# State space layer: one table set, GpSimd in softplus, last step and outputs by halves of the channels

## The diff under test

Softplus runs by halves of the channels: B and C's product stands between the two delta products, one table set with both exponential and logarithm is loaded ahead of all, and GpSimd does one subtraction of each half. The last of the 16 steps has its product with C on VectorE, half by half behind each scan; the gate and the output products follow by halves, and the two short products of the token tail are one. The addition of `ln_b` goes from VectorE to GpSimd. Left out below: semaphores `xt_pad` and `ffn1_out`, which are taken away elsewhere.

```diff
@@ -828,7 +827,8 @@
 
             for m in range(KD):
                 from_xt([PS[:, 4 + 2 * m + h, 0:TH] for h in range(2)], lambda k: wdt_s[:, k, 128 * m:128 * (m + 1)], "dt_psum")
-            from_xt([PS[0:2 * NS, h, 0:TH] for h in range(2)], lambda k: wx_s[:, k, D:D + 2 * NS], "bc_psum")
+                if m == 0:
+                    from_xt([PS[0:2 * NS, h, 0:TH] for h in range(2)], lambda k: wx_s[:, k, D:D + 2 * NS], "bc_psum")
             for m in range(2 * KD):
                 if m == 1:
                     pe.wait_ge(sem("bc_rows"), 2)
@@ -840,17 +840,43 @@
             pe.wait_ge(sem("diag_ready"), 1)
             for i, (d, ts, acc) in enumerate(Y_PARTS):
                 mm(acc, diagD[:, d, :], xs[:, d, ts], i < 3, False)
+
+            def y_main(n, d):
+                return mm(PS[:, d, 0:Y_CUT], ident[:, :], hC[:, n, d, 0:Y_CUT], False, False)
+
+            def y_tails(n):
+                return mm(PS[:, 2, 0:KD * (T - Y_CUT)].rearrange("p (k t) -> p k t", k=KD), ident[:, :],
+                          hC[:, n, :, Y_CUT:T], False, False)
+
             pe.sem_inc(sem("hc_read"), 2)
             keep_warm(3)
-            with pe.Fori(0, NS // 2) as i:
+            def y_products(n):
+                for d in range(KD):
+                    y_main(n, d)
+                y_tails(n).then_inc(sem("hc_read"), 1)
+
+            with pe.Fori(0, NS // 2 - 1) as i:
                 for n in range(2):
                     pe.wait_ge(sem("hc_done"), 2 * i + (n + 3))
-                    for d, ts, acc in Y_PARTS:
-                        last = mm(acc, ident[:, :], hC[:, n, d, ts], False, False)
-                    last.then_inc(sem("hc_read"), 1)
-            idle_products(7)
-            pe.wait_ge(sem("ys_ready"), 1)
-            token_products("attn1", lambda k, j: ys[:, k, tsl(j)], KD, lambda k: wout_s[:, k, :])
+                    y_products(n)
+            pe.wait_ge(sem("hc_done"), NS + 1)
+            y_products(0)
+            for d in range(KD):
+                pe.wait_ge(sem("hc_last"), d + 1)
+                y_main(1, d).then_inc(sem("hc_read"), 1)
+            y_tails(1).then_inc(sem("hc_read"), 1)
+            for k in range(KD):
+                if k == 0:
+                    idle_products(2)
+                pe.wait_ge(sem("ys_ready"), k + 1)
+                for j in range(NT - 1):
+                    last = mm(TM(j), ys[:, k, tsl(j)], wout_s[:, k, :], k == 0 and j % 2 == 0, k == KD - 1)
+                    if k == KD - 1:
+                        last.then_inc(sem("tm_ready"), 1)
+            pe.wait_ge(sem("ys_ready"), KD + 1)
+            for k in range(KD):
+                last = mm(TM(NT - 1), ys[:, k, tsl(NT - 1)], wout_s[:, k, :], k == 0, k == KD - 1)
+            last.then_inc(sem("tm_ready"), 1)
 
 
             keep_warm(12, root=7)
@@ -1197,29 +1223,36 @@
 
 
             xt_copy("attn1")
+            nc.scalar.preload_act_table_set("natural_log_exp_and_others")
             nc.scalar.activation(A_s[:, :, :], colv[:, COL["A_log"]:COL["A_log"] + KD * NS]
-                                 .rearrange("p (k n) -> p k n", k=KD), ACT.Exp).then_inc(sem("A_exp"), 1)
-            for m in range(KD):
+                                 .rearrange("p (k n) -> p k n", k=KD), ACT.Exp)
+
+            def dt_exp(m):
                 act.wait_ge(sem("dt_psum"), m + 1)
                 nc.scalar.activation(hs_[:, 1, m].rearrange("p (h t) -> p h t", h=2), PS[:, 4 + 2 * m:6 + 2 * m, 0:TH], ACT.Abs,
                                      bias=col("b_dt", m)).then_inc(sem("dt_abs"), 1)
                 act.wait_ge(sem("dt_abs"), m + 1)
                 nc.scalar.activation(hs_[:, 0, m], hs_[:, 1, m], ACT.Exp, scale=-1.0).then_inc(sem("dt_e"), 1)
 
+            def dt_log(m):
+                act.wait_ge(sem("dt_u"), m + 1)
+                nc.scalar.activation(dBx[:, 1, m], dBx[:, 0, m], ACT.Ln).then_inc(sem("dt_ln"), 1)
+
+            def xz_copy(m):
+                act.wait_ge(sem("xz_psum"), m + 1)
+                dst = xs[:, m, :] if m < 2 else zs[:, m - 2, :]
+                nc.scalar.activation(dst.rearrange("p (h t) -> p h t", h=2), XZ_PS(m), ACT.Copy).then_inc(sem("xz_read"), 1)
+
+            dt_exp(0)
             act.wait_ge(sem("bc_psum"), 1)
             for h in range(2):
                 nc.scalar.activation(bc_s[0:2 * NS, TH * h:TH * (h + 1)], PS[0:2 * NS, h, 0:TH], ACT.Copy)\
                     .then_inc(sem("bc_rows"), 1)
-
-            def xz_copy(m):
-                act.wait_ge(sem("xz_psum"), m + 1)
-                dst = xs[:, m, :] if m < 2 else zs[:, m - 2, :]
-                nc.scalar.activation(dst.rearrange("p (h t) -> p h t", h=2), XZ_PS(m), ACT.Copy).then_inc(sem("xz_read"), 1)
-
-            for m in range(KD):
-                act.wait_ge(sem("dt_u"), m + 1)
-                nc.scalar.activation(dBx[:, 1, m], dBx[:, 0, m], ACT.Ln).then_inc(sem("dt_ln"), 1)
-                xz_copy(m)
+            dt_log(0)
+            dt_exp(1)
+            xz_copy(0)
+            dt_log(1)
+            xz_copy(1)
             act.wait_ge(sem("A_ready"), 1)
             act.wait_ge(sem("dA_zero"), KD)
@@ -1406,15 +1439,26 @@
             dispatch("ffn0", 1)
             collect("ffn0", 1)
 
+            for m in range(KD):
+                pool.wait_ge(sem("dt_rest"), m + 1)
+                nc.gpsimd.tensor_tensor(dl[:, m], dr[:, m], hs_[:, 0, m], ALU.subtract).then_inc(sem("dt_part"), 1)
+
+            def outputs(i, n):
+                pool.wait_ge(sem("scan_half"), 8 * i + (2 * n + 4))
+                pool.wait_ge(sem("hc_read"), 4 * i + (n + 1))
+                pool.wait_ge(sem(f"C{n}"), 16 * i + 16)
+                return nc.gpsimd.tensor_tensor(hC[:, n % 2, :, :], hs_[:, n % 2, :, :],
+                                               bcC[:, n:n + 1, :].to_broadcast([128, KD, T]), ALU.mult)
+
             pool.sem_inc(sem("hc_done"), 2)
-            with pool.Fori(0, NS // 4) as i:
+            with pool.Fori(0, NS // 4 - 1) as i:
                 for n in range(4):
-                    pool.wait_ge(sem("scan_half"), 8 * i + (2 * n + 4))
-                    pool.wait_ge(sem("hc_read"), 4 * i + (n + 1))
-                    pool.wait_ge(sem(f"C{n}"), 16 * i + 16)
-                    nc.gpsimd.tensor_tensor(hC[:, n % 2, :, :], hs_[:, n % 2, :, :],
-                                            bcC[:, n:n + 1, :].to_broadcast([128, KD, T]), ALU.mult)\
-                        .then_inc(sem("hc_done"), 1)
+                    outputs(i, n).then_inc(sem("hc_done"), 1)
+            for n in range(3):
+                outputs(NS // 4 - 1, n).then_inc(sem("hc_done"), 1)
+            for j in range(NT):
+                ins = nc.gpsimd.tensor_tensor(tile(H, j), tile(H, j), row("ln_b")[0:TILE_N[j]], ALU.add)
+            ins.then_inc(sem("ln_b_added"), 1)
 
             for e in range(E1):
                 for q, (j, n) in enumerate(PAIRS):
@@ -1732,9 +1775,9 @@
             all_stats(H)
             layer_norm_h()
 
-            def normed_residual(tm0, scale_row, shift_row):
-
-                for j in range(NT):
+            def normed_residual(tm0, scale_row, shift_row, shifted=None):
+
+                for j in range(NT if shift_row else 0):
                     mark(v.tensor_tensor(tile(H, j), tile(H, j), row(shift_row)[0:TILE_N[j]], ALU.add))
                 for q in range(len(PAIRS)):
                     tile_in(tm0, 2 * q)
@@ -1746,6 +1789,8 @@
                     mark(v.scalar_tensor_tensor(tile(TMP, j), tile(TMP, j), tile(mv, j)[:, 0:1], row(scale_row)[0:TILE_N[j]],
                                                 ALU.subtract, ALU.mult))
                 join()
+                if shifted:
+                    dve.wait_ge(sem(shifted), 1)
                 for j in range(NT):
                     mark(v.scalar_tensor_tensor(tile(H, j), tile(TMP, j), tile(rs, j)[:, 3:4], tile(H, j), ALU.mult, ALU.add))
                 all_stats(H)
@@ -1831,27 +1876,41 @@
 
 
             ee, u, ln_u = hs_[:, 0], dBx[:, 0], dBx[:, 1]
-            for m in range(KD):
+
+            def dt_relu(m):
                 dve.wait_ge(sem("dt_abs"), m + 1)
-                v.tensor_scalar(dr[:, m, :].rearrange("p (h t) -> p h t", h=2), PS[:, 4 + 2 * m:6 + 2 * m, 0:TH],
-                                col("b_dt", m), 0.0, ALU.add, ALU.max).then_inc(sem("dt_relu"), 1)
+                mark(v.tensor_scalar(dr[:, m, :].rearrange("p (h t) -> p h t", h=2), PS[:, 4 + 2 * m:6 + 2 * m, 0:TH],
+                                     col("b_dt", m), 0.0, ALU.add, ALU.max))
+
+            def dt_rest(m):
                 dve.wait_ge(sem("dt_e"), m + 1)
                 v.tensor_scalar(u[:, m], ee[:, m], 1.0, None, ALU.add).then_inc(sem("dt_u"), 1)
                 dve.wait_ge(sem("dt_u"), m + 1)
-                link(v.scalar_tensor_tensor(ee[:, m], u[:, m], 1.0, ee[:, m], ALU.subtract, ALU.subtract))
-                dve.wait_ge(sem("dt_relu"), m + 1)
```

(54 more changed lines are left out.)

## The computation

```python
xz = x_in @ W_in
x, z = (xz[..., :D], xz[..., D:])
proj = x @ W_x
delta_raw = proj[..., :D]
B_ssm = proj[..., D:D + N]
C_ssm = proj[..., D + N:]
delta = jax.nn.softplus(delta_raw @ W_dt + b_dt)
A = -jnp.exp(A_log)
dA = jnp.exp(jnp.einsum('bld,dn->bldn', delta, A))
dBx = jnp.einsum('bld,bln->bldn', delta * x, B_ssm)
# for each token: h = dA_t * h + dBx_t;  y_t = sum over n of h * C_t
y = jnp.moveaxis(ys, 0, 1) + x * D_param
y = y * jax.nn.silu(z) @ W_out
res = y + x_in
return (res - mu) * jax.lax.rsqrt(var + LN_EPS) * ln_g + ln_b
```

## Baseline

| | before |
|---|---|
| time, median of 3 runs | 824.14 us (819.3 to 826.62) |
| profiled execution: its time, its span | 819.34 us, 817.5 us |
| busy PE, DVE, ACT, POOL | 92%, 43%, 31%, 16% |
| granted TensorE clock, mean | 0.998 |
| the 32 scans (L1874) | 41.6 us, mean 1340 ns |
| the 16 products with C on GpSimd (L1415) | 56.4 us, mean 3522 ns |

### Its profile

The page is one execution under the profiler, slowest core; times in us unless marked ns, Lnnn a source line. Parts: engine busy times, 40 slices in busy tenths (PEclk is TensorE's granted clock), DMA queues, the critical chain, the costliest instruction groups (busy, mean ns, idle before and its releaser), DMA issues.

```text
span 817.5 us, 12549 instructions
## 1 busy us (share of the span) xinstructions
PE 748.4 (92%) x4399; PEld 588.8 (72%) x4399; DVE 349.4 (43%) x989; ACT 257.4 (31%) x596; POOL 133.4 (16%) x100
## 2 busy tenths in 40 slices
PE   9999899999875689899988999999998999999996
PEld 6587588898533345674755579899985558999985
DVE  2214660000699967576849531111137732111113
ACT  1233234443443322563584221221211211212211
POOL 2000020002059930033040030000040040000004
PEclk9999999999999999999999999999999999999999
DMA  9950014895466512000000818889960524998953
GB/s 320 382 203 1 1 49 158 311 316 178 177 181 152 130 33 83 1 2 0 1 1 6 329 65 283 309 311 315 321 224 4 206 71 137 318 331 296 335 188 94
DMA packets 39267, 139.41 MB, mean 171 GB/s; under 512 B 5696, under 2 KB 20224, under 8 KB 27840
## 3 DMA queue, kind: packets, MB, share of 16 engines
q1 hardware_dynamic: 36992, 133.06, 46.8%
q0 software_dynamic: 2240, 5.90, 2.3%
HBM read 127.58 MB, written 11.35 MB: 170 GB/s over the span
## 4 chain that ended last, share of the span: by engine, by line
PE 60%; DVE 15%; issue 9%; DMA 7%; POOL 4%; ACT 3%; SPq 1%; DVEq 0%; POOLq 0%; ACTq 0%
PE PS L484 57%; DVE arena L1874 4%; DMA arena<-x_slots 3%; PE PS L542 1%; DMA arena<-bc_scratch 1%; POOL arena L1402 1%; POOL arena L1415 1%; DVE stats L1483 1%; DMA gatew<-gate_w 1%; SPq L338 1%; PE PS L507 1%; DVE stats L1476 1%; POOL arena L1428 1%; DVE arena L2000 1%; DMA arena<-y_slots,posu 1%
## 5 line engine op out<-in xcount | busy, mean ns | idle before, releaser
L484 PE MATMUL PS<-arena 128*128 128x128 f32 (+3 forms) x2442 | 368.3, 310 | 8.5 <-DVE arena L2003 3.1
L484 PEld LDWEIGHTS PS<-arena 128*128 128x128 f32 (+1 forms) x2442 | 325.8, 191 | 38.6 <-issue 7.5
L1684 DVE TENSOR_TENSOR arena<-arena,PS 128x384 f32<-128x384 f32 (+1 forms) x62 | 30.3, 488 | 201.0 <-ACT arena L1096 201.0
L484 PE MATMUL PS<-warm 128*128 128x512 bf16 (+1 forms) x388 | 95.1, 373 | 7.2 <-DVE rs L1467 5.9
L1096 ACT ACTIVATE arena<-PS 128x384 f32<-128x384 f32 x62 | 30.4, 490 | 162.6 <-PE PS L484 162.6
L1402 POOL DMA_INDIRECT arena<-y_slots,posu x25 | 23.9, 955 | 340.3 <-DMA y_slots<-arena 333.6
L484 PEld LDWEIGHTS PS<-warm 128*128 128x128 bf16 x388 | 37.8, 101 | 49.4 <-DVE rs L1467 9.4
L1415 POOL TENSOR_TENSOR arena<-arena 128x1152 f32<-128x1152 f32 x16 | 56.4, 3522 | 33.5 <-DVE arena L1874 33.5
L484 PE MATMUL PS<-arena,ident 128*128 128x512 f32 (+1 forms) x128 | 38.0, 440 | 21.5 <-POOL arena L1415 21.5
L1389 POOL DMA_INDIRECT x_slots<-XH,posu x25 | 24.2, 966 | 178.4 <-DVE posu L1636 171.7
L1696 DVE SCALAR_TENSOR_TENSOR H<-arena,wgt,H 128x256 f32<-128x256 f32 (+1 forms) x25 | 12.0, 480 | 89.3 <-DMA arena<-y_slots,posu 88.9
(11 more groups left out here) (282 smaller groups left out, 856.2 us busy)
## 6 DMA issues: line engine op xcount, KB each, us to landing
arena<-w_moe SPq DMA_DIRECT2D x31, 1152.0 KB, 5.5
arena<-w_moe SPq DMA_DIRECT2D x31, 1024.0 KB, 5.5
arena<-w_moe SPq DMA_DIRECT2D x20, 1026.0 KB, 5.4
arena<-bc_scratch SPq DMA_DIRECT2D x32, 288.0 KB, 3.8
arena<-x_slots SPq DMA_DIRECT2D x41, 128.0 KB, 2.8
y_slots<-arena SPq DMA_DIRECT2D x40, 128.0 KB, 2.0
wx<-w_sh SPq DMA_DIRECT2D x1, 2176.0 KB, 17.6
wsh<-w_moe SPq DMA_DIRECT2D x1, 2052.0 KB, 15.3
```

The costliest lines, as they stand in the source:

```text
L484: return nc.tensor.matmul(out_, l, r, start=start, stop=stop, skip_group_check=True)
L1684: ins = v.tensor_tensor(hid_b[x][:, 0:full], sg_s[x][:, 0:full], PS[:, 2 * x + 1, 0:full], ALU.mult)
```

## A guess before measuring

VectorE was taken to pace the 16 middle steps, unchanged. Terms of -0.6 us ahead of the first scan and -1.2 us behind the last summed to -1.8 us (0.2%): 822 us predicted, between 816 and 827.

## On the chip

Slower: a run takes 0.58% more time than it did.

| | before | after |
|---|---|---|
| median of 40 runs each, same comparison | 821.84 us | 826.55 us |
| ratio after / before, 95% interval | | 1.0058 (1.0043 to 1.0073) |
| profiled execution: its time, its span | 819.34, 817.5 us | 824.26, 822.4 us |
| mean granted TensorE clock in it | 0.998 | 0.990 |

The kernel became slower by 0.58%, 3.5 to 6.0 us. A saving of 1.8 us had been forecast. The time of after lies inside the range given, but it moved to the other side.

What follows compares the result with a forecast made beforehand.

Steps and rivals of the forecast that it cites:

- The 16 steps in the middle are untouched.: State loop: VectorE's input product and two scans fill each step, so the change acts only before and behind the scans.
- Ahead of the first scan: From the delta products to the first scan: delta whole near 226.9 us, where its first product started at 227.5; -0.6 us.
- The last pair of scans waits until TensorE has read the product of two steps back: Last step: its scans wait for TensorE's reading until 291.4 us, where before they started at 289.1.
- a gain of 1.2 us behind the last scan: Last scan to residual: output products start near 297.5 us in place of 298.65 and last 4.7 as before; -1.2 us.
- hidden behind the output products: Addition of `ln_b`: already hidden behind the output products before the change, so moving it gives nothing.
- The granted clock falls to half around the output products: Output products: fewer warm products halve TensorE's clock; they take 4.7 us more, and the next products with them.
- the way to the other side: Strongest way to a slower kernel: the clock at half around the output products, about 829 us; no separate chance given.

## Review

### Why the prediction was wrong

**What the measured loss is made of.** The change made the kernel slower by 0.58% (0.43 to 0.73), 4.7 us. The main cause is the order in which two engines start in the last steps of the state loop. GpSimd's last three products with C were taken out of their loop. In the loop a register instruction ahead of each product waits for the scan; outside it the product itself waits, and starts 0.02 to 0.03 us ahead of VectorE's input product instead of 0.12 us behind it. The input product then waits for all of GpSimd's, and takes 3.80 us and not 1.36. It does so twice, and the steps 12 and 13 (of 0 to 15) take 6.4 us and not 3.98: 4.9 us, more than the 3.87 us that the stage from the first delta product to the residual's statistics lost in net.

It was shown both ways. The old kernel with only GpSimd's last four products outside the loop took 832.3 us against 823.7 (ratio 1.0119, 1.0084 to 1.0154), with its stage 6.9 us longer. The new kernel with an operation of 0.09 us ahead of those products had its input products at 1.36 us again, and its stage at 88.26 us, against 92.69 without it and 88.82 in the old kernel. And with GpSimd made to wait for the input product, the new kernel took 823.0 us (ratio 0.9981, 0.9946 to 1.0016), where with the order left as it was, those three products in a loop of one turn, it took 827.8 in the same comparison (1.0041, 1.0009 to 1.0072). The stages are from one trace of each kernel.

**"The 16 steps in the middle are untouched."** This is the step that failed. The arithmetic of the steps 12 to 14 was the same, but GpSimd's form of waiting was not. The diff shows it: the loop of GpSimd became one turn shorter, and three products stand behind it. The old profile showed that the two engines contend, since GpSimd's product took 3.65 us beside an input product and some 2.6 with none beside it (5.27 us for the last two); the whole order hung on a lead of 0.12 us. The forecast took VectorE's pace of 3.98 us a step, with 1.36 us for the input product, as fixed.

**Ahead of the first scan a gain of 0.6 us was forecast.** It came out as a loss of 0.15 (16.61 us against 16.46). The second half's delta product was as late as foreseen, and GpSimd's subtractions took 1.40 and 1.85 us, near the 1.8 estimated. What was left out was again the contest: the negation of A, 32 elements wide, took 1.38 us beside GpSimd where it took 0.17, and one pass of the first half took 1.50 and not 0.75. The negation stands ahead of the second half's passes; its 1.2 us are more than the missing 0.75. No run took it away, so this rests on the trace.

**"The last pair of scans waits until TensorE has read the product of two steps back", and a gain of 1.2 us behind the last scan.** The wait was real: with the order of the engines put right by the small operation, the last step's scan waited 2.45 us for the reading, and came 13.00 - 10.61 = 2.39 us later, where 2.3 had been foreseen. From that scan to the residual's statistics it then took 11.69 us against 14.79 before, a gain of 3.10. The balance is -0.71 us where -1.2 was forecast. The missing 0.5 is again a contest, in a term that was put at nothing: the addition of `ln_b`, "hidden behind the output products", runs on GpSimd beside the last step's two products with C, which took 0.95 and 1.26 us there and 0.76 each in the kernel in which GpSimd waited for the input product and its additions were over sooner. This too is read from traces; no run moved that addition. In the change as made, the wait was mostly hidden behind the later steps: VectorE stood idle 0.77 us for it.

**What the sum would have been.** With the order of the engines put right, the stage gained 0.71 - 0.15 = 0.56 us in its trace, and not the 1.8 forecast. That the time of the change still lies within the range given, 816 to 827 us, is owed to the width of the range; it moved the other way.

**"The granted clock falls to half around the output products": the way to the other side.** The clock did fall, but sooner and for another reason. TensorE sat idle for 4.21 us while VectorE and GpSimd stood in line, and its next reading took 4.21 us at a granted clock of 0.50, where readings at full clock took 2.21. By the output products it was at 1.0 again. With unused products in those gaps the clock stayed at 1.0 and the stage took 91.66 us against 92.69: 1.0 us.

**What is open.** The stage accounts for 3.9 of the 4.7 us, and the interval of the whole begins at 3.5. With the cause mended by the small operation and two tail products, however, the kernel still took 1.0029 times as long as before (1.0008 to 1.0050), while its stage was 0.56 us shorter in the trace; mended by the wait it took 0.9981 times as long, with a stage 0.96 us longer. The expert layers differ from trace to trace with the same code. From the normalization ahead of the second routed layer to the one behind it went 168.61 us before and 171.39 after; in the kernels with the order mended it was 169.08 and 170.34 (small operation, one and two tail products) and 166.99 (the wait). The first routed layer, ahead of all that the change touches in this stage, took from 117.7 to 121.7 us in the eight traces. Whether the change moves these layers as a whole, or whether that is chance, wasn't settled.

### What to carry to other kernels

Where VectorE and GpSimd hold each other up, a duration in the profile belongs to the order of their starts: look for pairs that start within some 0.1 us of each other, and ask what each would take if the other were first. Taking a few turns out of a loop isn't neutral: here it moved a wait from a register instruction onto the operation, and its start forward. The same holds for small work moved to GpSimd, such as the subtraction and the addition of `ln_b` here: it costs where a VectorE operation of the path runs beside it. Where the order matters, set it with a dependence or with a small operation, and let the engine that the path runs through start first.

### What the runs showed of the hardware

- VectorE's product of 1152 elements with both operands in SBUF took 1.36 us where it started first and 3.80 where GpSimd's started 0.02 to 0.03 us ahead; GpSimd's took 2.61 first and 3.64 to 3.76 behind it. The scans, which read their decay from PSUM, went on at 1.3 us each beside GpSimd. A negation of 32 elements on VectorE took 0.17 us alone and 1.38 beside GpSimd's subtraction.
- GpSimd's product started 0.2 to 0.3 us behind the scan where a register instruction carried the wait, and 0.08 us where the product did. A loop of one turn gave the second form.
- The granted clock fell to 0.50 behind an idle stretch of TensorE of 4.0 to 4.2 us. In the kernel in which GpSimd waited for the input product it also fell, with idle stretches of 1.77 and 2.00 us between readings of 2.21; with 1.77 us each time it held. What made the difference there was not tried.
